# A pre-norm block with windowed attention and a spiking feed-forward: the second layer norm's output turned by transposing transfers, the projection moved inside its step, half of Wv loaded later

### Which function is being tuned?

```python
def genetic_fitness(g):                       # g: heads x t x 64, window of 128 back
    corr = (g @ g.T) / (|g_i| |g_j| + 1e-8) * mask
    corr = (corr + 1) / 2
    denom = mean(corr, axis=3) + 0.5
    fitness = 1 / (denom * sum(1 / denom))
    return softmax(corr * fitness[..., None] masked)

n = layernorm(x)
attn = genetic_fitness(n @ Wg.T + bg)
x = x + (attn @ (n @ Wv.T + bv)) @ Wo.T + bo
h = square(relu(layernorm(x) @ W_fc.T))       # 4096 wide
y = h @ W_proj.T
x = x + spikes(y) / 5                         # 5 leaky steps, spikes counted by thresholds on y
```

### What does the change do?

Three things change. x2n is turned by a transposing transfer that SyncE issues, straight into `xT2a` or `xt2`; the turn on TensorE, the copy on ScalarE and their semaphores go, and whoever waited for them (the store, the first feed-forward matrix, VectorE before it writes the single buffer x2n again) waits for the transfer. In each step the projection stands between the sums of ones and the sums of values instead of at the head of the step. The second half of Wv is requested once the fifth tile of x has landed instead of straight behind the first half.

```diff
+        def turn_x2(tt):
+            sp.wait_ge(s_x2n, tt + 1)
+            if tt >= 6:
+                sp.wait_ge(s_xst[tt % 2], 16 * ((tt - 4) // 2))
+            dst = xT2a if tt < 4 else xt2[tt % 2]
+            dst = dst[:].rearrange("p (c q) -> p c q", c=NC)
+            if tt < 4:
+                dst = dst[:, :, 128 * tt:128 * tt + 128]
+            sp.dma_start_transpose(out=dst, in_=x2n[:]).then_inc(s_tx[tt % 2], 16)
...
             sp.dma_start(out=x2d[128 * tt:128 * (tt + 1), :], in_=x2[tt % 2][:]
                          ).then_inc(s_x2st[tt % 2], 16)
+            turn_x2(tt)
             if tt - 1 >= 4:
                 store_xt(tt - 1)
...
-        for nh in range(2):
-            load_cols(wv_sb, wvT, nh, s_wv[nh])
+        load_cols(wv_sb, wvT, 0, s_wv[0])
+        gp.wait_ge(s_x[0], 48)
+        load_cols(wv_sb, wvT, 1, s_wv[1])
...
         for d in range(NB):
-            oc = o_chunk(d)
-            if oc is not None:
-                (the projection: bias row, then 8 matmuls with wo_sb)
             if d < ND and 2 * d + 2 < 2 * ND:
                 score(2 * d + 2)
-            tt = at_step(d, 9)
-            if tt is not None:
-                te.wait_ge(s_x2n, tt + 1)
-                te.wait_ge(s_x2, min(2 * NT, 2 * tt + 4))
-                turn(psT[1], x2n).then_inc(s_t2, 1)
             if d < ND:
                 if 2 * d + 3 < 2 * ND:
                     score(2 * d + 3)
...
                 weigh(d, "ones", bank(5), s_den)
+            if o_chunk(d) is not None:
+                project(o_chunk(d))
+            if d < ND:
                 if d > 0:
                     te.wait_ge(s_pv, d)
                 weigh(d, "v", bank(4), s_PV)
...
                 ve.wait_ge(s_rs2, tt + 1)
                 if tt > 0:
-                    ve.wait_ge(s_t2, tt)
+                    wait_x2(ve, tt - 1)
                 ve.tensor_scalar(x2n[:], x2[tt % 2][:], ...)
...
-            tt = at_step(d, 9)
-            if tt is not None:
-                sc.wait_ge(s_t2, tt + 1)
-                (ScalarE copies psT[1] to xT2a or xt2)
```

More of the change, by code:

```diff
@@ L208, in build_core @@
                                          sem("x2n"))
-    s_t2, s_xt2 = sem("t2"), sem("xt2")
+    s_tx = [sem("tx0"), sem("tx1")]
     s_xst = [sem("xst0"), sem("xst1")]
@@ L294, in wait_turned, with wait_x2 @@
             engine.wait_ge(s_tg[t % 3], 16 * (t // 3 + 1))
-    NB = 2 * (NT - 1) + 9 + 1
+    def wait_x2(engine, tt):
+        engine.wait_ge(s_tx[tt % 2], 16 * (tt // 2 + 1))
+    NB = 2 * (NT - 1) + 8 + 1
     def o_chunk(d):
@@ L376, in load_x2r @@
                          ).then_inc(s_x2r[tt % 2], 16)
+        def turn_x2(tt):
[7 more added lines that the diff above has]
+            sp.dma_start_transpose(out=dst, in_=x2n[:]).then_inc(s_tx[tt % 2], 16)
         def store_xt(tt):
-            sp.wait_ge(s_xt2, tt + 1)
+            wait_x2(sp, tt)
             sp.dma_start(out=xtd[tt, :, :], in_=xt2[tt % 2][:]).then_inc(s_xst[tt % 2], 16)
@@ L400, in sync_program @@
         load_xT2(1)
-        sp.wait_ge(s_x2n, NT)
         for i in range(2):
@@ L648, in weigh, with project @@
             mm.then_inc(s, 1)
+        def project(oc):
+            tt, nh = oc // 2, oc % 2
+            g = tt // 2
+            te.wait_ge(s_pv, 4 * (g + 1))
+            if tt > 0:
+                te.wait_ge(s_x2, 2 * tt - 1 + nh)
+            else:
+                te.wait_ge(s_ch, 2)
+                te.wait_ge(s_vh, 3 + nh)
+            te.matmul(bank(nh), w64_sb[:], cvh[:, 512 * nh:512 * nh + 512], start=True,
+                      stop=False)
+            for c in range(NC):
+                mm = te.matmul(bank(nh),
+                               pvT[g % 2][:, 256 * c + 128 * (tt % 2):256 * c + 128 * (tt % 2) + 128],
+                               wo_sb[:, 1024 * c + 512 * nh:1024 * c + 512 * nh + 512],
+                               start=False, stop=(c == NC - 1))
+            mm.then_inc(s_O, 1)
         def first_matrix(F):
@@ L655, in first_matrix @@
                 if b == 0:
-                    te.wait_ge(s_xt2, 4)
+                    wait_x2(te, 2)
+                    wait_x2(te, 3)
                 else:
@@ L680, in second_matrix @@
                     te.wait_ge(s_x2, 2 * NT)
-                    te.wait_ge(s_xt2, NT)
                 if tt >= 2:
@@ L977, in vector_program @@
                     ve.wait_ge(s_xst[i], 16 * 6)
-                ve.wait_ge(s_t2, NT)
+                for tt in range(NT - 2, NT):
+                    wait_x2(ve, tt)
             for tti in range(4):
```

### What did one profiled run look like?

How to read it: one execution, slowest core, us unless ns; L and a number is a source line. 1 busy time by engine, 2 the same in 40 slices (tenths; PEclk the granted TensorE clock), 3 DMA queues, 4 the chain that set the end, 5 groups by cost and what they waited for, 6 DMA issues and landing times.

```text
span 769.4 us, 12698 instructions; the slowest of 8 cores (766.3 to 769.4 us)
## 1 busy us (share of the span) xinstructions
PE 713.3 (93%) x4225; PEld 341.4 (44%) x4292; DVE 469.3 (61%) x734; ACT 276.6 (36%) x464; POOL 46.7 (6%) x44
## 2 busy tenths in 40 slices
PE   3489999988988889989999999999999999999996
PEld 1234444435555545434444444444444444444442
DVE  1579999858988887543246643165743265643457
ACT  3346666448788877333100133100233000332000
POOL 1013223120000000000000000000000000000000
PEclk9899999999999999999999999999999999999998
DMA  8698997376789959999412200122200023100031
GB/s 157 116 215 153 175 185 145 69 119 144 166 180 202 219 180 181 228 202 192 120 55 68 77 21 0 55 65 76 80 1 1 1 80 84 56 1 0 15 96 55
DMA packets 62912, 81.45 MB, mean 106 GB/s; under 512 B 36737, under 2 KB 41217, under 8 KB 61826
## 3 DMA queue, kind: packets, MB, share of 16 engines
q1 hardware_dynamic: 52226, 57.58, 27.5%
q0 software_dynamic: 10624, 23.07, 21.5%
HBM read 75.39 MB, written 19.92 MB: 124 GB/s over the span
## 4 chain that ended last, share of the span: by engine, by line
PE 75%; DVE 9%; issue 6%; DMA 5%; ACT 5%; DVEq 0%; ACTq 0%; SPq 0%; POOLq 0%
PE ps L668 28%; PE ps L692 27%; PE ps L514 5%; PE ps L530 5%; ACT e L1071 3%; PE ps L716 3%; DMA wg_sb<-wgT 2%; DMA x2d<-x 2%; PE psT L488 2%; DVE cnt L959 1%; PE ps L636 1%; DMA xa<-xin 1%; DVE st L760 1%; DVE pvT L910 1%; DVE x L897 1%
## 5 line engine op out<-in xcount | busy, mean ns | idle before, releaser
L1077 ACT ACTIVATE frb<-ps 128x512 f32<-128x512 f32 x128 | 76.4, 597 | 314.4 <-PE ps L668 297.7
L882 DVE TENSOR_TENSOR hA<-frb 128x512 bf16<-128x512 f32 x96 | 64.7, 690 | 79.6 <-ACT frb L1077 79.6
L959 DVE SCALAR_TENSOR_TENSOR cnt<-ps,cnt 128x512 bf16<-128x512 f32 x128 | 88.6, 692 | 15.8 <-DVE cnt L954 5.4
L692 PE MATMUL ps<-wpB,hA 128*128 128x512 bf16 x374 | 84.8, 379 | 0.5
L954 DVE TENSOR_SCALAR cnt<-ps 128x512 bf16<-128x512 f32 x32 | 22.0, 688 | 93.9 <-PE ps L692 93.9
L530 PE MATMUL ps<-wg_sb,xnT 128*128 128x512 bf16 x251 | 60.6, 394 | 7.7 <-ACT xnT L999 5.2
L668 PE MATMUL ps<-xT2a,wfcB 128*128 128x512 bf16 x254 | 66.3, 383 | 0.1
L668 PE MATMUL ps<-xT2a,wfcA 128*128 128x512 bf16 x252 | 65.7, 382 | 0.4 <-issue 0.2
L668 PE MATMUL ps<-xT2b,wfcA 128*128 128x512 bf16 x256 | 65.7, 379 | 0.0
L668 PE MATMUL ps<-xT2b,wfcB 128*128 128x512 bf16 x256 | 65.7, 379 | 0.0
L1071 ACT ACTIVATE e<-ps 128x1024 bf16<-128x1024 f32 (+1 forms) x64 | 60.2, 994 | 6.4 <-PE ps L618 6.3
(11 more groups left out here) (97 smaller groups left out, 932.9 us busy)
## 6 DMA issues: line engine op xcount, KB each, us to landing
xa<-xin SPq DMA_DIRECT2D x16, 512.0 KB, 5.2
xr<-xin SPq DMA_DIRECT2D x16, 512.0 KB, 8.0
x2d<-x SPq DMA_DIRECT2D x16, 512.0 KB, 9.5
x2r<-x2d SPq DMA_DIRECT2D x16, 512.0 KB, 4.2
out<-ob SPq DMA_DIRECT2D x32, 256.0 KB, 2.0
wfcA<-wfcT POOLq DMA_DIRECT2D x4, 1024.0 KB, 12.8
wfcB<-wfcT POOLq DMA_DIRECT2D x4, 1024.0 KB, 13.9
xtd<-xt SPq DMA_DIRECT2D x12, 256.0 KB, 9.7
```

The lines of the kernel that those rows point to most:

```text
L692: mm = te.matmul(bank(y0 + nh), hid(f)[:, 128 * tti:128 * tti + 128], wproj(f, nh), start=(f == 0), stop=(f == NF - 1))
L882: ve.tensor_tensor(hid(f), frb[F % 3][:], frb[F % 3][:], ALU.mult).then_inc(s_h, 1)
L959: op = ve.scalar_tensor_tensor(cnt[(n + k) % 2][:], y, TH[k], cnt[(n + k - 1) % 2][:], ALU.is_gt, ALU.add)
L1077: sc.activation(frb[F % 3][:], bank(FB[F % 4]), AF.Relu).then_inc(s_r, 1)
```

### What were the times without the change?

| what | before |
|---|---|
| median of 3 runs | 771.54 us (770.65 to 771.87) |
| profiled execution | 770.87 us, span of its slowest core 769.4 us (cores 766.3 to 769.4) |
| busy over the span | PE 713.3 us (93%), DVE 469.3 (61%), ACT 276.6 (36%), POOL 46.7 (6%) |
| 20 to 40 us | PE busy 10.1 of 20 us, granted clock 0.78, DMA share 0.67 |
| 220 to 260 us | PE busy 35.5 of 40 us, DVE 33.5, ACT 32.6, clock 1.00, DMA share 0.95 |
| 300 to 340 us | PE busy 36.1 of 40 us, clock 0.96, DMA share 1.04 |
| 400 us to the end | PE busy 361 of 370 us |

### What was predicted before the run?

No engine was taken as full; a chain of waits through exponentials, projection and back set the pace. Gains of 6.5 us over 13 pairs and 2 us from Wv, less 1.5 us, made 7 us less: 764.5 us, between 753 and 779.

### Did it help?

New time over old: 1.0365, so slower.

| what | before | after |
|---|---|---|
| median | 771.5 us (4 runs, 770.65 to 771.87) | 799.59 us (4 runs, 798.61 to 800.5) |
| ratio to before | | 1.0365, 95% interval 1.0348 to 1.0383 |
| spans of the cores | 766.3 to 769.4 us | 783.8 to 798.7 us |
| first x2n written, mean of 8 cores | 198.2 us | 199.6 us |
| from the first to the last x2n, mean of 8 cores | 141.4 us | 171.9 us |

The account below looks back on a forecast made before the run.

Parts of the forecast that it names:

- Slower transfers would give 1.5 us back: Around 300 us, where stores are already waited for, transfers grow slower and cost 1.5 us of the gain.
- The case for slower: VectorE waits about 9.5 us per transposing transfer into single-buffered x2n; 13 pairs lose about 20 us, near 790 us; slower: 0.32.
- A pair of steps would gain 0.5 us of its 8.74: From about 183 to 304 us, each pair of tiles' steps saves 0.5 us; over some 13 pairs, 6.5 us.
- The late half of Wv would save 2 us: Wv's second half no longer shares transfers with the fifth tile, whose 8.95 us lie on the chain; saves 2 us.

### Why was the prediction wrong?

The main cause of the 28 us is that the output of the second layer norm, x2n, now passes through a transposing transfer in SyncE's queue while the feed-forward weights are being loaded. Beside these loads a transposing transfer took 9.5 to 20.6 us on the slowest core instead of 2.8 to 4.5 us, x2n has one buffer, and VectorE stood 48 to 53 us per core waiting to write it again. With TensorE's turn put back, and the other two parts of the change kept, the kernel took 779.6 us instead of 799.6; with the weight loads cut to a sliver the transfers took 3.0 us at the median, the waits were gone, and the kernel took 775.7 us, though GpSimd, filling the weights in their place, held VectorE by 19.8 us in all on the slowest core. The remaining 8 us (779.6 against 771.5) are not tied as firmly to one part.

The steps of the prediction, one by one:

- *Slower transfers would give 1.5 us back.* This is the step that failed. The figure was taken for the stretch around 300 us alone, where a store was already waited for; that VectorE would wait for the new transfers too was left at nothing in the sum and priced only in the case for a slower kernel. On the slowest core VectorE waited for eight of them, and the stretch from the first to the last x2n grew by 30.5 us (mean of 8 cores).
- *The case for slower: about 790 us.* It had the mechanism right, one buffer and a transfer of some 9.5 us for each pair of steps (one tile), but that its sum came within 10 us is partly luck: it spread a loss of 20 us evenly over 13 pairs. Beside the loads of W_fc, the first feed-forward matrix, the transfers did take 9.5 to 11.4 us, but the first ten pairs lost only 3.8 us in all, since pairs without a load beside them were faster than before. Beside the loads of W_proj, the second matrix, which the prediction did not look at for this, the transfers took 17.1 to 20.6 us, and the last five pairs, in which W_proj is loaded, lost 26.7 us. The landing times of the first stage, 4.2 and 6.3 us, were of another load. The profile before held the warning: the stores of x2 in the same queue had a median of 9.5 us there, and the longest on the chain that ended last was this (start us, us, what):

```profile
292.69 14.13 DMA x2d<-x
```

- *A pair of steps would gain 0.5 us of its 8.74, by the turn and the copy taken away and the projection moved.* The direction was right and the size too small: where no weight load was in flight, three pairs in a row took 8.6, 7.9 and 7.3 us on the slowest core of the changed kernel, and three between two fills 7.6 us on average with the loads cut. The gain was real in a few pairs and drowned in the others. The moved projection alone does not give it: with it, but with the turn left on TensorE, the first eleven pairs took 98.5 us instead of 99.2 and the last four 48.1 instead of 42.2, since the turn then waited for x2 in nearly every pair (16.0 us against 3.0 before). The transfers without the moved projection were not measured.
- *The late half of Wv would save 2 us.* The fifth tile did land sooner, 5.2 us instead of 8.95 on the chain, but the half of Wv that it had been competing with then came late: TensorE waited 2.4 to 6.4 us for it, and the first x2n came 1.5 us later than before (mean of 8 cores). The prediction counted the transfer that got faster and not the one that was put behind it. With Wv loaded as before the first x2n of the changed kernel came 1.9 us sooner, but the whole was not faster but slower (805 to 807 us), so this part is not what cost the 28 us; why the later stretch grew by a further 5 us there is not explained.

A second buffer for x2n brought 787.3 us, in a single run, the fastest of four: the wait moved to the stores of x2, 27.5 us on a core in that kernel's profile, which lie in the same queue. So one buffer is where the wait is seen, and the crowded transfers are what it waits for. How the 28 us split between the two was not settled. Nor was it settled how much TensorE's granted clock adds, which was 0.77 in 320 to 340 us against 0.91 before, a mean of its two levels, 1.2 and 2.4 GHz: right behind an idle stretch of 13.9 us the projection's eight matmuls took 2.97 us, and half a pair later 1.89 us.

The Trainium skill, "DMA: Bandwidth & Descriptors", section on queues, rings and completion order, states that each DMA engine takes turns between the queues that have work, packet by packet. The traces fit with it, though they do not show the turns themselves: transfers of SyncE's queue landed in 2.2 to 5.1 us with that queue nearly alone and in 19.5 to 24.6 us beside GpSimd's weight loads. The Trainium skill, "Advanced Engine Details and Errata", section "X-Bar Transpose (TRN2)", says that such transfers are as fast as plain ones; here they took 2.8 us against 2.2 for a store of the same size, and 20.6 against 19.5 when crowded.

### What carries over to other kernels?

Before work is moved from an engine to a transfer, read the landing times of the same queue in the same stretch, with its worst case and not its median over the run, and ask which loads of other queues are in flight there. If the transfer's source has one buffer, its landing time is a floor under the period of the loop, and an engine that others wait for will stand on it. A second buffer helps only as far as the other transfers of that queue still land in time. When a load is put later to let another through, find its first reader and count what that reader will wait.

### What did the runs show of the hardware?

A fill on GpSimd held some instructions of VectorE: in the kernel with the weight loads cut, a normalizing instruction (x2n, a `tensor_scalar`) of 0.81 us took 6.49 us beside a fill of 6.87 us, and two more took 3.1 us beside fills of 3.5 us. VectorE's masking (a `tensor_tensor`) ran at its usual length, 1.27 us for two, beside a fill of 10.3 us. The Trainium skill, "SBUF — State Buffer", section on SBUF's two separate sides, tells of a port pair that the two engines share as an exclusive lock, which certain VectorE instructions or a GpSimd one hold for a whole instruction; this trace agrees. Transposing transfers of 128 x 1024 in bf16 landed in 2.8 to 3.7 us without weight loads beside them on the slowest core, so they were not slow by themselves; beside loads of W_proj they took 17.1 to 20.6 us in the changed kernel, and a plain store of the same 256 KB 19.5 us.
